# A token tower on one core: attention scores from 64 rows of each half, phases as four products of 64 by 64

### What is the reference?

```python
key_phase = _encode_phase(x, kw1, kb1, kw2, kb2)      # tanh(tanh(x w1 + b1) w2 + b2) * PI, 32 phases
query_phase = _encode_phase(x, qw1, qb1, qw2, qb2)
value = jnp.einsum('bld,ed->ble', x, vw) + vb
mem_real = jnp.cumsum(cos_k * v_exp, axis=1)
mem_imag = jnp.cumsum(sin_k * v_exp, axis=1)
retrieved = jnp.sum(mem_real * cos_q + mem_imag * sin_q, axis=2)
return retrieved / norm                                # sqrt(position * 32)
```

### Which lines change?

Queries have no zero rows any more: `query_hi` and `query_lo` are tiles of 128 rows and 512 columns, each made by one instruction. A score product takes the 64 rows of one half alone, for key and query, and each half has its bank: half 0 bank 6, half 1 bank 7. The products of the halves alternate. The early and late part of a sequence are done in one go: sequence 0 behind window 0, sequence 1 behind up 2 and 3, ahead of window 2. A mask instruction takes one half's 384 columns; both of sequence 0 stand where "early" stood. Phases take the 64 rows of their kind: key half 0, query half 0, key half 1, query half 1. Both banks are waited for ahead of the first product, and a semaphore that nobody waits for (`scores_begun`, `phases_begun`) is raised between. The zeroing in the setup is gone.

```diff
-    6: [("scores0_early", 2), ("scores1_early", 2), ("expert0", 3), ("expert2", 3), ("expert4", 3), ("expert6", 3)],
-    7: [("scores0_late", 2), ("scores1_late", 2), ("expert1", 3), ("expert3", 3), ("expert5", 3), ("expert7", 3)],
+    6: [("scores0_0", 2), ("scores1_0", 2), ("expert0", 3), ("expert2", 3), ("expert4", 3), ("expert6", 3)],
+    7: [("scores0_1", 2), ("scores1_1", 2), ("expert1", 3), ("expert3", 3), ("expert5", 3), ("expert7", 3)],
...
-        query_hi, query_lo = (sb(f"query_{part}", [P, 2, HALF], fp32r) for part in ("hi", "lo"))
+        query_hi, query_lo = (sb(f"query_{part}", [P, HALF], fp32r) for part in ("hi", "lo"))
...
-                    eng.wait_ge(feature_hi_ready, 3 * (i - LAG_FEATURES) + 1)
+                    eng.wait_ge(feature_hi_ready, 2 * (i - LAG_FEATURES) + 1)
...
-            for query in (query_hi, query_lo):
-                V.tensor_copy(query[:, :, :], over_last(zero[:, :].broadcast_to([P, 2]), HALF)).then_inc(s_query_zero, 1)
-            dve.wait_ge(s_query_zero, 2)
...
-                rows = [slice(half * D, (half + 1) * D) for half in range(2)]
-                for half in range(2):
-                    V.tensor_copy(query_hi[rows[half], half, :], feature["q"][rows[half], :])\
-                        .then_inc(feature_hi_ready, 1)
-                for half in range(2):
-                    dve.wait_ge(feature_hi_ready, 3 * g + half + 2)
-                    V.tensor_tensor(query_lo[rows[half], half, :], feature["q"][rows[half], :],
-                                    query_hi[rows[half], half, :].bitcast(fp32), ALU.subtract)\
-                        .then_inc(feature_ready, 1)
+                V.tensor_copy(query_hi[:, :], feature["q"][:, :]).then_inc(feature_hi_ready, 1)
+                dve.wait_ge(feature_hi_ready, 2 * g + 2)
+                V.tensor_tensor(query_lo[:, :], feature["q"][:, :], query_hi[:, :].bitcast(fp32),
+                                ALU.subtract).then_inc(feature_ready, 1)
...
-                def mask_scores(seq, part):
-
-                    cols, at = (SEQ, 0) if part == "early" else (P, SEQ)
-                    job = f"scores{seq}_{part}"
+                def mask_scores(seq, half):
+
+                    job = f"scores{seq}_{half}"
                     b = BANK_OF[job]
                     wait_full(eng, job, i)
-                    V.tensor_tensor(attn[:, seq, :, at:at + cols],
-                                    bank[b][:, 0:2 * cols].rearrange("p (h c) -> p h c", h=2),
-                                    mask[:, at:at + cols].unsqueeze(1).broadcast_to([P, 2, cols]),
-                                    ALU.mult).then_inc(free[b], 1)
+                    V.tensor_tensor(attn[:, seq, half, :], bank[b][:, 0:3 * P], mask[:, :], ALU.mult)\
+                        .then_inc(free[b], 1)
...
-                    mask_scores(0, "early")
+                    mask_scores(0, 0)
+                    mask_scores(0, 1)
...
-                    mask_scores(0, "late")
-                    mask_scores(1, "early")
-                    mask_scores(1, "late")
+                    mask_scores(1, 0)
+                    mask_scores(1, 1)
...
-                def scores(seq, part):
+                def scores(seq):
 
                     if not attend:
                         return
-                    if part == "early" and seq == 0:
-                        eng.wait_ge(feature_ready, 3 * (i - LAG_ATTEND) + 3)
-                    job = f"scores{seq}_{part}"
-                    b = BANK_OF[job]
-                    first = seq * SEQ + (P if part == "late" else 0)
-                    n = (seq + 1) * SEQ - first
-                    wait_free(eng, job, i)
+                    if seq == 0:
+                        eng.wait_ge(feature_ready, 2 * (i - LAG_ATTEND) + 2)
+                    for half in range(2):
+                        wait_free(eng, f"scores{seq}_{half}", i)
+                    eng.sem_inc(scores_begun, 1)
                     products = ((key_hi, query_hi), (key_hi, query_lo), (key_lo, query_hi))
-                    for m, (key, query) in enumerate(products):
-                        last = T.matmul(bank[b][:, 0:2 * n].rearrange("p (h c) -> p h c", h=2),
-                                        key[:, first:first + P], query[:, :, first:first + n],
-                                        start=(m == 0), stop=(m == 2))
-                    last.then_inc(full[b], 1)
+                    end = (seq + 1) * SEQ
+                    for part in range(2):
+                        first = seq * SEQ + part * P
+                        at = slice(0, SEQ) if part == 0 else slice(SEQ, SEQ + P)
+                        for m, (key, query) in enumerate(products):
+                            for half in range(2):
+                                rows = slice(half * D, (half + 1) * D)
+                                b = BANK_OF[f"scores{seq}_{half}"]
+                                last = T.matmul(bank[b][:, at], key[rows, first:first + P], query[rows, first:end],
+                                                start=(m == 0), stop=(m == 2))
+                                if m == 2 and part == 1:
+                                    last.then_inc(full[b], 1)
 
                 def retrieve():
 
                     wait_free(eng, "retrieved", i)
                     for seq in range(2):
-                        wait_taken(eng, f"scores{seq}_late", i)
+                        for half in range(2):
+                            wait_taken(eng, f"scores{seq}_{half}", i)
...
                     windows(0)
-                    scores(0, "early")
+                    scores(0)
                     up(0, 1)
                     windows(1)
-                    scores(0, "late")
                     up(2, 3)
-                    scores(1, "early")
+                    scores(1)
...
-                scores(1, "late")
...
-                    by_halves("phase_k", lambda k: phase_k_w[:, :], lambda k: hidden[:, :], i)
-                    by_halves("phase_q", lambda k: phase_q_w[:, :], lambda k: hidden[:, :], i)
+                    for s in "kq":
+                        wait_free(eng, f"phase_{s}", i)
+                    eng.sem_inc(phases_begun, 1)
+                    for half in range(2):
+                        for s, weights in (("k", phase_k_w), ("q", phase_q_w)):
+                            b = BANK_OF[f"phase_{s}"]
+                            rows = slice(0, D) if s == "k" else slice(D, P)
+                            last = T.matmul(bank[b][half * D:(half + 1) * D, :], weights[rows, :],
+                                            hidden[rows, half * HALF:(half + 1) * HALF], start=True, stop=True)
+                            if half == 1:
+                                last.then_inc(full[b], 1)
```

More of the change, by code:

```diff
@@ L230, in build @@
         s_ident = sem("s_ident")
-        s_query_zero = sem("s_query_zero")
         s_zero = sem("s_zero")
@@ L249, in build @@
         feature_ready = sem("feature_ready")
+        scores_begun = sem("scores_begun")
+        phases_begun = sem("phases_begun")
         split_hi = sem("split_hi")
```

### What does the profiler show before the change?

One profiled execution on the slowest core, in us unless ns is written; L12 is line 12 of the kernel. 1 busy time (PEld: TensorE's weight loads), 2 busy tenths in 40 slices (PEclk: granted clock), 3 DMA queues, 4 the chain that ended last, 5 costly groups with the idle time before them and its releaser, 6 DMA issues.

```text
span 661.4 us, 10684 instructions
## 1 busy us (share of the span) xinstructions
PE 577.5 (87%) x3268; PEld 395.7 (60%) x3268; DVE 561.0 (85%) x1064; ACT 360.0 (54%) x595; POOL 442.8 (67%) x436
## 2 busy tenths in 40 slices
PE   3777799998999999898999999899999989887865
PEld 2445375756757575666757475676657566555544
DVE  3266789999999999999899999999998999997872
ACT  1545684755646475664647475564647566454230
POOL 6464536769586876859587776958687680917356
PEclk9999999999999999999999999999999999998898
DMA  5741313040323214031322304032231400000000
GB/s 153 207 144 29 116 43 103 17 113 30 87 72 85 74 25 134 0 104 54 87 71 58 100 16 118 25 87 71 71 88 32 127 3 14 1 16 1 16 17 16
DMA packets 32889, 43.42 MB, mean 66 GB/s; under 512 B 24423, under 2 KB 24679, under 8 KB 32871
## 3 DMA queue, kind: packets, MB, share of 16 engines
q0 software_dynamic: 10240, 37.76, 19.9%
q1 hardware_dynamic: 22630, 5.43, 3.5%
HBM read 38.98 MB, written 4.19 MB: 65 GB/s over the span
## 4 chain that ended last, share of the span: by engine, by line
POOL 31%; PE 25%; issue 20%; DVE 19%; ACT 3%; DMA 2%; POOLq 1%; DVEq 0%
POOL window L419 15%; PE bank L1002 5%; POOL add L446 4%; POOL add L448 4%; DVE scaled L736 4%; POOL rstd L435 3%; PE bank L1050 3%; PE bank L972 3%; PE bank L948 3%; PE bank L982 2%; DVE normed L739 2%; POOL key_lo L461 2%; DVE normed L738 2%; PE bank L1091 2%; DVE query_lo L713 2%
## 5 line engine op out<-in xcount | busy, mean ns | idle before, releaser
L419 POOL DMA_INDIRECT window<-in_emb,start x128 | 140.7, 1100 | 41.7 <-issue 39.7
L1002 PE MATMUL bank<-down_hi,act_hi 128*128 128x512 f32 x256 | 108.7, 425 | 22.8 <-DVE picked L751 22.2
L435 POOL TENSOR_TENSOR rstd<-variance,minus_half 128x8 f32<-128x8 f32 x32 | 53.9, 1686 | 96.7 <-DVE variance L730 96.7
L501 ACT ACTIVATE window_t<-bank 128x512 f32<-128x512 f32 (+1 forms) x156 | 87.4, 594 | 33.5 <-PE bank L972 33.4
L1002 PE MATMUL bank<-down_hi,act_lo 128*128 128x512 f32 x256 | 101.9, 398 | 0.0
L1002 PE MATMUL bank<-down_lo,act_hi 128*128 128x512 f32 x256 | 101.7, 397 | 0.0
L972 PE MATMUL bank<-ident,window 128*128 128x128 f32 (+1 forms) x640 | 93.3, 279 | 6.7 <-DMA window<-in_emb,start 3.7
L751 DVE TENSOR_TENSOR picked<-bank,weight 128x512 f32<-128x512 f32 x128 | 86.7, 688 | 12.5 <-PE bank L1002 7.8
L446 POOL TENSOR_TENSOR add<-picked 128x512 f32<-128x512 f32 x64 | 88.4, 1381 | 7.9 <-DVE picked L751 7.9
L972 PEld LDWEIGHTS bank<-ident,window 128*128 128x128 f32 (+1 forms) x640 | 75.8, 144 | 21.7 <-DMA window<-in_emb,start 4.4
L1002 PEld LDWEIGHTS bank<-down_hi,act_hi 128*128 128x128 f32 x256 | 48.5, 190 | 53.0 <-issue 38.4
(11 more groups left out here) (148 smaller groups left out, 1165.7 us busy)
## 6 DMA issues: line engine op xcount, KB each, us to landing
out_h<-result SPq DMA_DIRECT2D x16, 256.0 KB
window<-in_emb,start POOLq DMA_INDIRECT x128, 3.9
picked<-in_wd SPq DMA_DIRECT2D x2, 256.0 KB
picked<-in_bd SPq DMA_DIRECT2D x16, 2.0 KB
picked<-in_conv_w SPq DMA_DIRECT2D x1, 144.0 KB
conv_wt<-in_conv_w SPq DMA_DIRECT2D x1, 128.0 KB
picked<-in_w SPq DMA_DIRECT2D x2, 64.0 KB
x_rows<-in_x SPq DMA_DIRECT2D x1, 64.0 KB, 1.9
```

What stands on the lines that cost most here:

```text
L419: eng.indirect_dma_start(out=window[:, t, 0:WINDOW], out_offset=None, in_=emb, in_offset=bass.IndirectOffsetOnAxis(ap=start8[:, t:t + 1], ...
L435: G.tensor_tensor(rstd[s][:, :], variance[s][:, :], minus_half[:, :], ALU.pow)\
L501: S.activation(window_t[0:rows, k, half * HALF:(half + 1) * HALF], bank[BANK_OF[job]][0:rows, :], ACT.Copy).then_inc(free[BANK_OF[job]], 1)
L1002: last = T.matmul(bank[b][:, :], a[:, k, cols], w[:, k, :], start=(k == 0 and n == 0), stop=(k == 1 and n == 2))
```

### What were the times without the change?

| | |
|---|---|
| runs | 665.21, 663.7, 665.94 us, median 665.21 |
| profiled execution: span from first to last instruction | 661.4 us |
| its own time | lies with the runs, 2.3 to 4.5 us above the span |
| PE busy | 577.5 us (87%), 3268 instructions |
| DVE busy | 561.0 us (85%), 1064 |
| POOL busy | 442.8 us (67%), 436 |
| ACT busy | 360.0 us (54%), 595 |
| chain of waits, by engine | POOL 31%, PE 25%, issue 20%, DVE 19% |

### Faster or slower?

Run time went down by 2.7%.

The changed kernel took 647.05 us (median of 4 runs, 645.43 to 648.6) against 664.8 for the kernel before on the same chip: a ratio of 0.973, interval 0.971 to 0.976. On another chip the same kernel gave 644.9, ratio 0.968 (0.964 to 0.972). The forecast was 641.0 with a range of 630 to 654.

A forecast was written before the change was run, and what follows sets the result against it. No engine was full: a circle of DVE and POOL, shutting each other out, set the 37.74 us round. Rounds minus 13.6, before them minus 5.3, behind minus 5.3: span 661.4 to 637.2, plus 3.8 gives 641, range 630 to 654.

The forecast's parts named there:

- leg B: Round from POOL's second-norm inverse root to its first-norm root; forecast to fall from 15.84 to 14.61 us, bounds 13.9 to 15.3.
- the ends: Time before and behind the eleven repeating rounds; forecast to save 5.3 us before them and 5.3 us behind them.
- leg A: Rest of the round, from POOL's first-norm root to the next second-norm root; forecast to stay 21.9 us, other bound 20.95.
- The wait of 0.56 and the delays by query_lo: Leg B on POOL: its root's 0.56 wait for DVE's variance and add delays of 0.35 and 0.32 would go.
- 13.9 if the second 128x256 add also comes free: Lower bound of leg B, in us, should POOL's second 128x256 add also run undelayed.
- I give that back: those splits then run against POOL's adds, and the third cast must still wait for POOL's result: Leg A: DVE reaches its splits 1.0 us earlier, but this was counted as no gain.
- which ends at 280.14 whatever DVE does: Leg A: POOL's result, begun at 278.38 and lasting 1.76 us, was taken to end independently of DVE.
- that 1.76 under a rival: Rival, chance 0.12: splits slip ahead of POOL's result (1.76, where such an add takes 1.29); leg A 20.95, 631 us.
- Scores and phases: PE's products per round: scores from 2.46 to 1.75 us, phases from 1.87 to about 1.0.
- The two rivals in which row halves take turns: Products on row halves not side by side: 664 to 667 us, chance 0.06; paying at each turn, 697, chance 0.07.
- "In the round it feeds base and turn_q, both with POOL behind them, so it is worth nothing there": Shorter phases on PE, minus 0.9 us, were counted as no gain in the rounds, only outside them.
- The new wait: Scores of sequence 0 must wait for pick 7, and DVE for them before mask; forecast hidden, 0.3 cover if DVE later.

The follow-up runs named there:

- two_queries: Changed kernel with query_hi and query_lo made again by two instructions of 64 rows each; 665.4 us, ratio 0.999 to the kernel before.
- mask_twice: Changed kernel with DVE doing both masks of sequence 1 a second time into an unread tile, 0.95 us more work; 649.0 us, ratio 0.976.
- old_phases: Changed kernel with the phase products of 128 rows as they were before; 660.8 us, ratio 0.992 to the kernel before.
- after: The changed kernel itself, as first profiled; 647.05 us, ratio 0.973 to the kernel before.
- pick7_early: Changed kernel with pick 7 moved ahead of the variance of the first norm; 646.3 us, ratio 0.971 to the kernel before.
- after_again: The changed kernel run once more, unaltered, on another chip; 644.9 us, ratio 0.968 to the kernel before.
- halves_in_turn: Changed kernel with the three score products of half 0 issued ahead of those of half 1, not alternating; 645.5 us, ratio 0.971.
- late_in_place: Changed kernel with the 128-column score part of sequence 1 back in its old place ahead of retrieve; 655.0 us, ratio 0.988.
- phases_only: Kernel before with only the four phase products changed to 64 by 64; 662.5 us, ratio 0.996.
- key_lo_on_dve: Changed kernel with key_lo subtracted by DVE right behind query_lo instead of by POOL; 641.3 us, ratio 0.965 to the kernel before.
- lo_dve_pick7: Changed kernel with key_lo on DVE and pick 7 ahead of the variance; 643.4 us, ratio 0.968 to the kernel before.

### Why was the prediction right, and where it was not?

The direction was right, and so was what the forecast put most of the gain on: the freed leg B and the paired products. The time lay inside the range. That the point was only 6 us too low is in part luck, since terms were mis-sized in opposite directions. Between the first two profiles, where the span was forecast at 637.2 and came out at 644.2, the ends gave 0 in place of 10.6, leg B 1.0 less than forecast over the eleven rounds, and leg A 4.6 more.

*Leg B*, forecast 14.61, measured 14.70: right. The wait of 0.56 and the delays by query_lo went as said. `centred` used to hold the second 128x256 add (it took 1.27, and takes 0.72 now) and now holds the first 128x128 add (0.99, where a free one takes 0.46), which comes to the same. So the lower bound, "13.9 if the second 128x256 add also comes free", failed though its condition came true; its own rows give 14.1 and not 13.9 (14.61 less 0.54). The missing 0.09 lies ahead of key_lo, which begins 7.74 behind the root of norm 2 in place of 7.60: one of the gathers took 1.42 where it had taken 0.95. two_queries shows that the second query_lo and its standing behind POOL carried the leg.

*Leg A*, forecast 21.9, measured 21.48: mis-sized by 0.42, eleven times 4.6 us. "I give that back: those splits then run against POOL's adds, and the third cast must still wait for POOL's result" held: the cast at 274.23 ends 0.3 behind the result. But "which ends at 280.14 whatever DVE does" did not: from the root it ended at 9.93 and now ends at 9.52 (275.44 less 265.92). The result took 1.76 because one of DVE's got in ahead of it, and takes 1.43 now. Everything of DVE's behind that cast came 0.4 sooner with it, the variance too. The forecast named that 1.76 under a rival and left it out of its own leg. mask_twice bounds the term from the other side: 0.95 of work is 0.27.

*Scores and phases*: 1.67 a round (forecast 1.75) and 1.02 (forecast 1.0). The two rivals in which row halves take turns fell with the first profile. What the cheaper score products give by themselves, apart from their place and from the merged queries, no run took apart.

*"In the round it feeds base and turn_q, both with POOL behind them, so it is worth nothing there"*: this step failed. DVE waited 0.34 for PE ahead of `base`, and in leg B DVE was the later one, so in the kernel before the phases were worth 0.33 a round. In company they are worth 1.35 (412.9 us for the eleven rounds of old_phases, 398.0 for after), 0.55 of it in leg B and 0.8 in leg A, of which some 0.5 is the low clock: without them expert 5 is late and the root waits for the variance again. It did not show in the sum only because leg B had already been set at POOL's bound, which needs them. The parts do not add up: without the merged queries nothing is left of the gain, without the new phases a quarter is.

*The new wait* was forecast as hidden, and is hidden in after (pick7_early). For the case that DVE is the later one the forecast gave 0.3 of cover, counted at `scaled`. There the cover nearly held, as `scaled` ended 0.06 to 0.08 later in two_queries, but the wait cost 0.3 a round by the way that the forecast did not look at, PE's queue, and 1.4 where the granted clock fell behind PE's idle time. The clock was not in the forecast.

*The ends*, forecast -10.6: mis-sized, the largest miss. Profile against profile the time outside the rounds is 246.2 and 249.9 before, 246.2 and 243.9 after: about 3 gained, with as much between two executions. The legs show where it went. From the first root to the fourth 1.3 came of a forecast 2.8. The first full iteration, forecast 2.5, gained 1.36 in its leg B (16.01 to 14.65) and lost 1.27 in the leg ahead of it (19.42 to 20.69), where the clock was 0.66 at 85 to 90 us. That low clock is in after, after_again, pick7_early and mask_twice (0.66 to 0.77), each with a leg of 20.7; it is not in either profile of before, and not in halves_in_turn, where the leg is 19.46. Somewhat earlier, at 80 to 85 us, the clock was low in late_in_place (0.70, leg of 20.16), phases_only and two_queries (0.75 in both, legs of 19.4). In halves_in_turn and key_lo_on_dve it was low at 70 to 75 us (0.70 and 0.68), and in halves_in_turn the leg there is 13.31 in place of 11.38. So nine of the ten profiles with the new phases, all but lo_dve_pick7, have a low clock at some time between 70 and 92 us, and none of the four with the old phases has one. That the new phases bring it, and with it part of what the ends lost against the forecast, is a rival that no run set apart. At 534 to 571 us 1.45 came of a forecast 2.75 (legs of 21.64 and 14.89 became 21.29 and 13.79). Of the 2.5 behind that nearly nothing came (21.61 and 31.09, now 21.62 and 30.96). The forecast had summed PE's and DVE's savings there as if each were on the path; what takes their place was not tried. Nor is it settled what makes the clock fall near 85 us.

Rounds -17.2 and ends -3 make 20; the runs' medians differ by 17.8 and, on the second chip, by 20.8.

### What carries over to other kernels?

When one engine's wait is removed, ask of the work that is left which engine is now later and by how much; here whether VectorE came 1.2 us ahead of GpSimd or behind it decided if a new wait cost nothing or 0.3 to 1.4 a round. Parts need not add up: on one chip the phases alone gave 3 us, all but the phases 5, and both together 21. Undo each part from the finished kernel, not only do it alone. Outside the steady rounds take a second profile of the kernel before first: two executions differed there by more than the change gave.

### What did the runs show of the hardware?

In the records, products of the two row halves pair up although the kernel issues three of one half first (0.85 for six pairs, against 0.83 alternating). A small VectorE instruction with one input, of 0.17 when free, took 0.47, 0.87 and 1.28, each time to the end of a GpSimd add that had begun before it. The granted clock of TensorE fell in 12 of the 36 legs A of three kernels in which the engine stood idle for 1.31 to 2.1 us ahead of the scores, from 1.00 to a mean of 0.57 to 0.76 over 4 us; the least idle time with a fall was 1.54. In the 84 legs A of seven other kernels it stood idle there for 1.30 or less, and the clock stayed at 1.00 in all.
